# Third edge stage of a graph network: recurrences in one DVE instruction, layouts turned by ScalarE, float32r one-hot products

## The chip, the core and the metric

The kernel runs on one core of a Trainium2 chip. The core has five engines that run their own instruction streams and meet at semaphores: TensorE (PE in the profile, with its weight loads as PEld), VectorE (DVE), ScalarE (ACT), GpSimd (POOL) and SyncE (SP). The metric is device time in microseconds (us) of one execution; lower is better.

## The reference

Four graph layers follow each other on 12,500 nodes and 400,000 edges that are sorted by `dst`; after each, the layer's output is added to x and a layer norm taken. The change concerns the edge part of the fourth:

```python
row, col = edge_index[0], edge_index[1]            # src, dst
m = jnp.concatenate([x[row], x[col], edge_attr], axis=1)   # 64 + 64 + 32
h = jnp.maximum(m @ W1 + b1, 0.0)                  # 32 wide
h = jnp.maximum(h @ W2 + b2, 0.0)
h = h @ W3 + b3
s = jax.ops.segment_sum(h, col, num_segments=n)
...
agg_max = jax.ops.segment_max(h, col, num_segments=n)
```

The node part then takes mean and maximum through three more layers. Since the first product is linear, `m @ W1 + b1` is y[src] + z[dst] + edge_attr @ W1e, with y and z made once per node.

## The kernel before

The program is a row of stages, each a block in which every engine has its own stream; `edges_01`, `nodes_01`, `edges_2`, `nodes_2`, `edges_3`, `nodes_3`, with `fix_rows` after each edge stage. The order is written out by hand: each engine's code is a loop over tiles, and it waits for counts of semaphores. Nothing is scheduled by a planner.

`edges_3` gives each of the 128 partitions 3125 consecutive edges. A tile is SL3 = 16 edges per partition with 32 features each, 512 elements per partition; NS3 = 4 tiles make a turn c, 48 turns (CHUNKS3) and four tail tiles of 16, 16, 16 and 5 edges make 196 tiles. Tile n has number q = 0 to 3 in its turn. For each tile:

ScalarE (`load`) starts the transfers of the edge attributes `ea` and of `zs`, in which z stands only at the first edge of each run of equal dst. GpSimd fetches y[src] into `yg`, one indirect transfer (`gather`, line 141) for each of the 16 columns. Two columns are left out: column HOT3 = 4 of each tile comes from a one-hot product on TensorE, and column 8 of tile 1 of each turn is fetched row by row by SyncE (`row_tile`, `fetch_rows`). Before the gathers of a tile GpSimd waits that the tile four before has left `yg` (`pre`).

DVE (`spread_z`, line 2206) spreads z along the edges: 16 dependent steps, each a product with `same` (1 where an edge has the dst of the one before) and an addition. TensorE turns `ea` (line 2058), multiplies with W1e (2066), and adds `zx` and `yg` through products with the identity (2076, 2078); it waits for `got`, the landing of the gathers, ahead of these. ScalarE takes the ReLU (2152), TensorE multiplies with W2 (2085), ScalarE again (2165), TensorE with W3 (2092). DVE (`aggregate`) then runs two recurrences over the 16 edges, a sum (2223) and a maximum (2225), 32 steps per tile that write `run`; SyncE stores `run` to R3 in HBM (`store`).

The one-hot column: the table of y lies on 128 partitions with 98 rows each. `next_key` gives a key per edge, TensorE spreads it (`spread_key`, 2098), DVE compares it with 14 places (`one_hots`, 2237), and `find` (2105) multiplies 14 one-hot matrices by the table's blocks of 7 rows, each in three bf16 parts: 42 products of 224 columns. `pick` takes the right one of 7 (2240, 2243, 2244). These run one, two and three tiles ahead. `prepare` makes the three parts once (2260 to 2263).

DVE's order per tile, before:

```python
spread_z(c + (q + 1) // NS3, (q + 1) % NS3, SL3)
for work, m in ((pick, 1), (one_hots, 2), (next_key, 3)):
    if within(*after(c, q, m)):
        work(*after(c, q, m))
aggregate(c, q, SL3)
v.wait_ge(run_ready, NS3 * c + q + 1)
meta(c + 1, q)
```

Of the kernel before, what the change touches and what calls it, by code (L numbers as in the profile page):

```python
# [4 lines left out]
F32 = mybir.dt.float32  # L5
BF16 = mybir.dt.bfloat16
I32 = mybir.dt.int32
# [61 lines left out]
HOT3 = 4  # L69
# [1053 lines left out]
def fix_rows(nc, k, n, sets, maxima, spent=None):  # L1123
# [3 lines left out]
    with ExitStack() as ctx:  # L1127
# [6 lines left out]
        moved, pe_steps, v_steps = (ctx.enter_context(nc.semaphore(f"{s}{n}")) for s in ("fix_moved", "fix_pe", "fix_v"))  # L1134
        psT, psM = k.ps[0:MSG, 3, 0:P], k.ps[:, 4, 0:MSG]
# [67 lines left out]
def nodes_01(nc, k, ins):  # L1203

    with ExitStack() as ctx:
# [3 lines left out]
        def sem(name):  # L1209
# [34 lines left out]
                             "root", "x_new", "x2T_ready", "xh_ready", "parts_ready", "tab_made", "tab_ready", "ubs", "ub_ready"))  # L1244
        Y = k.Y.rearrange("(p b r) f -> p b (r f)", p=P, b=NB)
# [225 lines left out]
def edges_2(nc, k, ins):  # L1471
# [301 lines left out]
    fix_rows(nc, k, 2, ((k.R2, D),), False)  # L1773
# [147 lines left out]
def edges_3(nc, k, ins):  # L1921

    with ExitStack() as ctx:
# [7 lines left out]
        ea = sb("ea", [P, NS3, W])  # L1931
        zs = sb("zs", [P, NS3, W])
        zx = sb("zx", [P, NS3, W])
        yg = sb("yg", [P, NS3, W])
        run = sb("run3", [P, NS3, SL3, 2 * MSG])
        eaT = sb("eaT", [P, LANES, W])
        h1 = sb("h1", [P, LANES, W])
        h2 = sb("h2", [P, LANES, W])
        idx = sb("idx3", [P, NS3, SL3], I32)
        same = sb("same3", [P, NS3, SL3])  # L1940
        anew = sb("anew", [P, NS3, SL3])
# [4 lines left out]
        def by_rows(c, q):  # L1946
            return q == ROW_SLOT3 and not (isinstance(c, int) and c == CHUNKS3)

# [3 lines left out]
        idx_ready, turned, turned_c, pre, pre_r, mid, mid_r, fin, zready, run_ready, vsteps = (  # L1952
            sem(s) for s in ("idx_ready3e", "turned3", "turned_c3", "pre", "pre_r", "mid", "mid_r", "fin", "zready",
                             "run_ready3", "vsteps3"))
        ysb, y_rest = sb("ysb", [P, NB * MSG]), sb("y_rest", [P, NB * MSG])
        parts_y = [sb(f"y_part{i}", [P, NB * MSG], BF16) for i in range(3)]
        seq_i, place_i = sb("seq3_i", [P, HB2], I32), sb("place3_i", [P, HN], I32)
        seq, place = sb("seq3", [P, HB2]), sb("place3", [P, HN])
        hot_src, hot_key, hot_in = (sb(f"hot3_{s}", [P, NS3 * CHUNKS3]) for s in ("src", "key", "in"))
        key, mask = sb("key3", [P, 1]), sb("mask3", [P, HB2])  # L1960
        hot, picked = sb("hot3", [P, HN, P], BF16), sb("picked3", [P, HB2, MSG])
# [3 lines left out]
        psK, psP = k.ps[:, 1, 0:P], k.ps[:, 1, 2 * P:2 * P + HB2 * MSG]  # L1965
# [3 lines left out]
        LAST = CHUNKS3 - 1  # L1969

        def ps(stage, q):
            return k.ps[:, LANES * stage + (q % LANES if stage else 0), 0:W]
# [5 lines left out]
        def within(c, q):  # L1978
            return not (isinstance(c, int) and c >= CHUNKS3)

        def groups(steps):

            return [(4 * MSG * g, min(4, steps - 4 * g) * MSG) for g in range(-(-steps // 4))]

        def cuts(steps):

            return [(0, W, P)] if steps == SL3 else [(a, a + P, w) for a, w in groups(steps)]
# [4 lines left out]

        block = ctx.enter_context(nc.Block())

        @block.sync
        def _(sp):
            def store(c, q, steps=SL3):
                sp.wait_ge(run_ready, NS3 * c + q + 1)
                sp.dma_start(R3[:, bass.ds(c * CH3 + q * SL3, steps), :], run[:, q, 0:steps]).then_inc(stored[q], 16)
# [10 lines left out]
            sp.dma_start(ysb[:, :], k.ytab.rearrange("(p b) f -> p (b f)", p=P)).then_inc(y_loaded, 16)  # L2010
# [10 lines left out]
            for q, steps in enumerate(TAILS3):  # L2021
                store(CHUNKS3, q, steps)
            for q in range(NS3):
                sp.wait_ge(stored[q], 16 * (CHUNKS3 + (q < len(TAILS3))))

        @block.gpsimd
        def _(pool):
            pool.iota(seq_i[:, :], pattern=[[1, HB2]], base=0, channel_multiplier=0).then_inc(seqs_made, 1)
            pool.iota(place_i[:, :], pattern=[[1, HN]], base=0, channel_multiplier=HN).then_inc(seqs_made, 1)

            def slot(c, q, steps):
                hold(pool, idx_ready, NS3 * c + q + 1, k.passed)
                if not is_first(c):

                    hold(pool, pre, NS3 * c + q + 1 - NS3, k.passed)
                for t in range(steps):
                    if within(c, q) and t == HOT3 or by_rows(c, q) and t == ROW_AT3:
                        continue
                    gather(pool, yg[:, q, t * MSG:(t + 1) * MSG], k.ytab, idx[:, q, t:t + 1], got[q])

            def body(c):
                for q in range(NS3):
                    slot(c, q, SL3)

            turns(pool, CHUNKS3, body)
            for q, steps in enumerate(TAILS3):
                slot(CHUNKS3, q, steps)

        @block.tensor
        def _(pe):  # L2050
            def slot(c, q, steps):
                n, m = NS3 * c + q, q % LANES
                behind = lags(c, q, LANES)
                pe.wait_ge(loaded[q], 32 * c + 32)
                if lags(c, q, 1):
                    pe.wait_ge(turned_c, n)
                for a, w in groups(steps):
                    last = nc.tensor.transpose(ps(0, q)[0:w, a:a + P], ea[:, q, a:a + w], k.ident[:, :])
                last.then_inc(turned, 1)

                if behind:
# [546 lines left out]
```

## Time and profile before

| what | value |
|---|---|
| median of 3 runs | 12307.15 us |
| the 3 runs | 12224.36, 12307.15, 12311.1 us |
| span of the profiled execution | 12196.4 us |
| POOL busy over the span | 9127.5 us (75%) |
| DVE busy | 8544.8 us (70%) |
| PE busy | 6545.6 us (54%) |
| ACT busy | 1251.4 us (10%) |

The profiled execution has no time of its own beside its span; the lowest run is 28.0 us above that span and the median 110.8 us. Busy time on PE is modelled, since matmuls are pipelined. A share is a mean over all stages; each stage has its own limit, and `edges_3` lies from 8408 us to 12045 us, `fix_rows` included.

### The profile page before, as it was taken

The numbers are of one execution on the slowest core, as the hardware profiler recorded it, in microseconds if no ns is written. First come the engines' busy times: TensorE is split into PE (matmuls) and PEld (weight loads), VectorE is DVE, ScalarE is ACT, GpSimd is POOL, SyncE is SP. The second block draws the span as 40 slices with busy tenths as digits, with TensorE's granted clock in tenths as the row PEclk, the third lists the DMA queues.
The fourth block names the chain that finished last, engine by engine and source line by source line (L and its number), as shares of the span: only waits on it lengthen the run. The fifth ranks groups of instructions, "written<-read, shape, count | busy, mean of one in ns | idle before, by whom it ended". The sixth has DMA issues, their size and how long they took to land. (4 is left out here: it accounts for less than half of the span.)

```text
span 12196.4 us, 165302 instructions
## 1 busy us (share of the span) xinstructions
PE 6545.6 (54%) x32772; PEld 4143.4 (34%) x32772; DVE 8544.8 (70%) x24813; ACT 1251.4 (10%) x3613; POOL 9127.5 (75%) x9518
## 2 busy tenths in 40 slices
PE   2000011111110188888888888854776777777675
PEld 2000011111110043433333333423555555555554
DVE  8877467777753367777777777754777777777775
ACT  3111111111111151000000000000111111111111
POOL 7777777777777776777777777777777777777776
PEclk6555555555555598888888888866877777777776
DMA  6444444444444352222222223221222222222221
GB/s 169 123 117 117 114 128 116 118 118 116 118 119 116 91 176 81 68 76 68 76 72 68 76 68 76 72 60 47 78 71 69 71 69 71 76 71 71 69 71 49
DMA packets 752570, 1098.38 MB, mean 90 GB/s; under 512 B 270209, under 2 KB 373136, under 8 KB 750911
## 3 DMA queue, kind: packets, MB, share of 16 engines
q1 hardware_dynamic: 257925, 571.52, 13.2%
q0 software_dynamic: 314064, 291.39, 12.9%
q10 hardware_dynamic: 179944, 229.99, 6.6%
q14 instruction: 604, 4.94, 0.1%
q8 instruction: 33, 0.54, 0.0%
HBM read 539.04 MB, written 553.01 MB: 90 GB/s over the span
## 5 line engine op out<-in xcount | busy, mean ns | idle before, releaser
L141 POOL DMA_INDIRECT g<-in_edge_attr,idxs x3072 | 2946.3, 959 | 937.8 <-issue 857.9
L141 POOL DMA_INDIRECT yg<-ytab,idx x2885 | 2731.0, 947 | 880.0 <-issue 871.8
L141 POOL DMA_INDIRECT msg<-Y,idx x2775 | 2650.3, 955 | 847.7 <-issue 845.0
L1614 PE MATMUL ps<-x_part,hot 128*128 128x448 bf16 x10500 | 2213.7, 374 | 0.0
L614 DVE SCALAR_TENSOR_TENSOR run<-run,sameD 128x80 f32<-128x80 f32 x3072 | 906.4, 295 | 1316.7 <-DMA g<-in_edge_attr,idxs 875.6
L1614 PEld LDWEIGHTS ps<-x_part,hot 128*128 128x128 bf16 x10500 | 1057.1, 103 | 1308.5 <-issue 487.3
L1749 DVE SCALAR_TENSOR_TENSOR run<-run,same,msg 128x64 f32<-128x64 f32 x3125 | 891.5, 285 | 721.5 <-DMA msg<-Y,idx 613.8
L1003 PE MATMUL ps<-hot 128*98 128x128 bf16 x3072 | 373.1, 315 | 1811.3 <-DVE hot L721 1811.3
L2223 DVE SCALAR_TENSOR_TENSOR run<-run,same,ps 128x32 f32<-128x32 f32 x3125 | 774.3, 248 | 728.7 <-PE ps L2092 623.8
L1003 PEld LDWEIGHTS ps<-hot 128*98 128x98 bf16 x3072 | 332.7, 202 | 1851.9 <-DVE hot L721 1851.9
L2105 PE MATMUL ps<-y_part,hot 128*128 128x224 bf16 x8064 | 952.2, 286 | 12.1 <-DVE hot L2237 12.1
L2105 PEld LDWEIGHTS ps<-y_part,hot 128*128 128x128 bf16 x8064 | 871.1, 110 | 77.5 <-issue 12.3
L2206 DVE SCALAR_TENSOR_TENSOR zx<-zx,same,zs 128x32 f32<-128x32 f32 x3124 | 792.6, 254 | 132.5 <-DVE anew L2189 26.1
L618 DVE SCALAR_TENSOR_TENSOR runS<-runS,sameS,g 128x64 f32<-128x64 f32 x3072 | 850.7, 277 | 0.1
L2076 PE MATMUL ps<-ident,zx 128*128 128x128 f32 x1564 | 464.7, 395 | 552.1 <-DMA yg<-ytab,idx 530.3
L2225 DVE SCALAR_TENSOR_TENSOR run<-run,anew,ps 128x32 f32<-128x32 f32 x3125 | 756.7, 242 | 0.0
L1629 PE MATMUL ps<-W2r,rows_xT 64*128 64x512 f32 x1000 | 661.0, 793 | 16.4 <-DVE rows_xT L1677 16.4
L2076 PEld LDWEIGHTS ps<-ident,zx 128*128 128x128 f32 x1564 | 368.7, 289 | 706.4 <-issue 370.8
L342 PE MATMUL ps<-ident,X 128*128 128x128 f32 x224 | 50.9, 421 | 905.0 <-DVE X L327 898.5
L1664 DVE TENSOR_TENSOR hot<-ps,place 128x1792 bf16<-128x1792 f32 x250 | 503.6, 2014 | 0.9 <-PE ps L1620 0.9
L1686 DVE TENSOR_REDUCE msg<-by_rel 128x64 f32<-128x1024 f32 x250 | 473.0, 1892 | 8.6
L2078 PE MATMUL ps<-ident,yg 128*128 128x128 f32 x1564 | 438.6, 378 | 0.0
(409 smaller groups left out, 9537.4 us busy)
## 6 DMA issues: line engine op xcount, KB each, us to landing
R<-run SPq DMA_DIRECT2D x390, 320.0 KB, 2.3
msg<-Y ACTq DMA_DIRECT2D x6400, 0.2 KB
msg<-Y SPq DMA_DIRECT2D x6400, 0.2 KB
R<-run SPq DMA_DIRECT2D x195, 512.0 KB
R<-run SPq DMA_DIRECT2D x124, 800.0 KB, 5.3
v<-in_edge_attr ACTq DMA_DIRECT2D x384, 256.0 KB
yg<-ytab SPq DMA_DIRECT2D x6144, 0.1 KB
RA<-runS SPq DMA_DIRECT2D x256, 256.0 KB, 2.9
```

The source lines that it names most:

```text
L141: eng.indirect_dma_start(out=out, out_offset=None, in_=table, in_offset=bass.IndirectOffsetOnAxis(ap=index, axis=0)).then_inc(sem, 16)
L614: s.done(v.scalar_tensor_tensor(out=run80[:, q, t], in0=p80, scalar=sameD[:, q, t:t + 1], in1=run80[:, q, t], op0=ALU.mult, op1=ALU.add))
L618: last = v.scalar_tensor_tensor(out=runS[:, q, t], in0=pS, scalar=sameS[:, q, t:t + 1], in1=g64[:, q, t], op0=ALU.mult, op1=ALU.add)
L1003: last = nc.tensor.matmul(k.ps[0:NB, which, 0:P], hot[:, i % 2, t, 0:NB], hot[:, i % 2, t, NB:], start=isinstance(c, int) and c == a and i ...
L1614: last = nc.tensor.matmul(psX[:, u, :], hot[:, u, i, :], part[:, i * HB2 * D:(i + 1) * HB2 * D], start=i == 0 and part is parts_x[0], stop ...
L1629: last = nc.tensor.matmul(psW[:, u * RELS * D + a:u * RELS * D + a + 512], rows_xT[:, u * P:(u + 1) * P], W[:, a:a + 512], start=True, sto ...
L1749: ins_ = v.scalar_tensor_tensor(out=run[:, q, t, :], in0=prev, scalar=same[:, q, t:t + 1], in1=msg[:, q, t, :], op0=ALU.mult, op1=ALU.add)
L2076: nc.tensor.matmul(ps(1, q)[0:w, g:g + P], zx[:, q, g:g + w], k.ident[:, :], start=False, stop=False)
L2105: last = nc.tensor.matmul(psP, hot[:, i, :], part[:, i * HB2 * MSG:(i + 1) * HB2 * MSG], start=i == 0 and part is parts_y[0], stop=i == HN ...
L2206: last = v.scalar_tensor_tensor(out=o, in0=p, scalar=same[:, q, t:t + 1], in1=zs[:, q, t * MSG:(t + 1) * MSG], op0=ALU.mult, op1=ALU.add)
L2223: s.done(v.scalar_tensor_tensor(out=run[:, q, t, 0:MSG], in0=p[:, 0:MSG], scalar=same[:, q, t:t + 1], in1=h, op0=ALU.mult, op1=ALU.add))
L2225: b = v.scalar_tensor_tensor(out=run[:, q, t, MSG:], in0=p[:, MSG:], scalar=anew[:, q, t:t + 1], in1=h, op0=ALU.add, op1=ALU.max)
```

## The change

All recurrences of `edges_3` become single instructions. For that the feature index is moved outside and the 16 edges inside (layout `f t` for `t f`), and `tensor_tensor_scan` runs through all 512 elements of a partition; at the first edge of each feature the factor is 0 (or -HUGE for the maximum), and the carry from the tile before is put into that element first. The layouts are turned by ScalarE: `put_z` writes `zp` from `zs`, `widen` writes the factors `same_x` and `anew_x` for all 32 features, `put_run` writes `run` from `sums`. TensorE writes the result of W3 straight into the new order. z and y are added on DVE (`add_z`, with the wait for the gathers), so TensorE has four identity products of `u` for eight of `zx` and `yg`. The one-hot products take float32r with the table in two parts (its top 20 bits and the rest) and 7 blocks of 14 rows: 14 products of 448 columns. PSUM banks and buffers are laid out anew: `eaT`, `h1`, `h2` have one buffer for two. GpSimd waits for `u_ready` in the place of `pre`. One column of 16 still comes from the one-hot product. At the front of the second `fix_rows`, GpSimd clears a range of semaphores, as in the first.

Core of the diff:

```diff
-HOT3 = 4
+HN3, HB3 = 7, 14
+HOT3 = (4,)
...
-    fix_rows(nc, k, 2, ((k.R2, D),), False)
+    fix_rows(nc, k, 2, ((k.R2, D),), False, k.node_sems)
...
         def _(sp):
-                sp.wait_ge(run_ready, NS3 * c + q + 1)
+                sp.wait_ge(run_put, NS3 * c + q + 1)
...
         def _(pool):
-                    hold(pool, pre, NS3 * c + q + 1 - NS3, k.passed)
+                    hold(pool, u_ready, NS3 * c + q + 1 - NS3, k.passed)
...
         def _(pe):
+            def slot(c, q):
+                n, m = NS3 * c + q, q % LANES
+                if lags(c, q, 1):
+                    pe.wait_ge(pre_r, n)
                 pe.wait_ge(turned_c, n + 1)
+                nc.tensor.matmul(psPre, k.W1e[:, :], eaT[:, :], start=True, stop=False)
+                pe.wait_ge(u_ready, n + 1)
+                for a in range(0, W, P):
+                    last = nc.tensor.matmul(psPre[:, a:a + P], u[:, m, a:a + P], k.ident[:, :], start=False, stop=a + P == W)
                 last.then_inc(pre, 1)
...
+                nc.tensor.matmul(psMid, k.W2e[:, :], h1[:, :], start=True, stop=True).then_inc(mid, 1)
+                if within(*after(c, q, 2)):
+                    find(*after(c, q, 2), 0)
...
+                for a in range(0, W, P):
+                    last = nc.tensor.matmul(psF[m][:, :, a // MSG:(a + P) // MSG], h2[:, a:a + P],
+                                            k.W3e[:, :].rearrange("k (t f) -> k f t", f=MSG), start=True, stop=True)
                 last.then_inc(fin, 1)
...
         def _(act):
+            def put_z(c, q):
...
+                act.copy(zp[:, m], zs[:, q, :].rearrange("p (t f) -> p f t", f=MSG)).then_inc(zp_ready, 1)
+            def widen(c, q):
...
+                act.copy(same_x[:, q, :, 1:], over(same[:, q, 1:], 1, MSG)).then_inc(wide_ready, 1)
+                act.copy(anew_x[:, q, :, 1:], over(anew[:, q, 1:], 1, MSG)).then_inc(wide_ready, 1)
+            def put_run(c, q):
...
+                act.copy(run[:, q].rearrange("p t (s f) -> p s f t", s=2), sums[:, m]).then_inc(run_put, 1)
...
         def _(v):
+            def spread_z(c, q):
...
+                    s.link(v.scalar_tensor_tensor(out=zp[:, m, :, 0], in0=zx[:, 1 - m, :, SL3 - 1], scalar=same[:, q, 0:1],
+                                                  in1=zp[:, m, :, 0], op0=ALU.mult, op1=ALU.add))
+                v.tensor_tensor_scan(out=flat(zx[:, m]), data0=flat(same_x[:, q]), data1=flat(zp[:, m]), initial=0.0,
+                                     op0=ALU.mult, op1=ALU.add).then_inc(spread_ready, 1)
+            def add_z(c, q):
...
+                v.wait_ge(got[q], 16 * (SL3 - left) * c + 16 * (steps_of(c, q) - (left if within(c, q) else 0)))
...
+                v.tensor_tensor(u[:, m].rearrange("p (t f) -> p t f", f=MSG), yg[:, q].rearrange("p (t f) -> p t f", f=MSG),
+                                zx[:, m].rearrange("p f t -> p t f"), ALU.add).then_inc(u_ready, 1)
+            def aggregate(c, q):
...
+                s.link(v.scalar_tensor_tensor(out=m0[:, :], in0=sums[:, 1 - m, 1, :, SL3 - 1], scalar=anew[:, q, 0:1],
+                                              in1=h[:, :, 0], op0=ALU.add, op1=ALU.max))
...
+                s.link(v.tensor_tensor_scan(out=flat(sums[:, m, 0]), data0=flat(same_x[:, q]), data1=flat(h), initial=0.0,
+                                            op0=ALU.mult, op1=ALU.add))
+                s.link(v.tensor_copy(h[:, :, 0], m0[:, :]))
+                v.tensor_tensor_scan(out=flat(sums[:, m, 1]), data0=flat(anew_x[:, q]), data1=flat(h), initial=-HUGE,
+                                     op0=ALU.add, op1=ALU.max).then_inc(run_ready, 1)
...
+                s.link(v.tensor_scalar(y_top, ysb.bitcast(I32), 12, 12, ALU.logical_shift_right,
+                                       ALU.logical_shift_left))
+                v.tensor_copy(parts_y[0][:, :], y_top.bitcast(F32)).then_inc(parts_done, 1)
+                v.tensor_tensor(parts_y[1][:, :], ysb, y_top.bitcast(F32), ALU.subtract).then_inc(parts_done, 1)
...
+            def slot(c, q):
+                add_z(c, q)
+                for i in range(HOTS3):
+                    for work, m in ((pick, 1), (one_hots, 2)):
+                        if within(*after(c, q, m)):
+                            work(*after(c, q, m), i)
+                if within(*after(c, q, 3)):
+                    next_keys(*after(c, q, 3))
+                if exists(*after(c, q, 1)):
+                    spread_z(*after(c, q, 1))
+                aggregate(c, q)
```

How the rows stand on DVE, first tile of the turn loop. Before (`zx` is the spread z, `run` the running sum and maximum; the pair 2223, 2225 comes 16 times per tile):

```order
L2206 SCALAR_TENSOR_TENSOR zx<-zx,same,zs 128x32 x16
...
L2240 TENSOR_TENSOR mask<-seq,hot_in 128x7
...
L2243 TENSOR_TENSOR picked<-ps,mask 128x224
L2244 TENSOR_REDUCE yg<-picked 128x32
...
L2237 TENSOR_TENSOR hot<-ps,place 128x1792
...
L2223 SCALAR_TENSOR_TENSOR run<-run,same,ps 128x32
L2225 SCALAR_TENSOR_TENSOR run<-run,anew,ps 128x32
```

The same tile on DVE now (rows 2231, 2264 and 2267 are the three scans, which the list names by a kindred operation; ISA and REGISTER_ALU rows left out):

```order
L2248 TENSOR_TENSOR u<-yg,zx 128x512
...
L2278 TENSOR_TENSOR mask<-seq,hot_in 128x14
...
L2282 TENSOR_TENSOR picked<-ps,mask 128x448
L2284 TENSOR_REDUCE yg<-picked 128x32
...
L2275 TENSOR_TENSOR hot<-ps,place 128x896
...
L2229 SCALAR_TENSOR_TENSOR zp<-zx,same,zp 128x32
L2231 SCALAR_TENSOR_TENSOR zx<-same_x,zp 128x512
...
L2262 SCALAR_TENSOR_TENSOR ps<-sums,same,ps 128x32
L2264 SCALAR_TENSOR_TENSOR sums<-same_x,ps 128x512
L2266 COPY ps<-m_3 128x32
L2267 SCALAR_TENSOR_TENSOR sums<-anew_x,ps 128x512
```

The 48 short rows of a tile have become three long ones, the addition of y and z stands first, and the spreading of z has moved from the front of the tile to just ahead of the aggregation.

On TensorE, the same tile before (`zx` and `yg` are added by identity products, four of each; the one-hot products of a later tile come last):

```order
L2066 MATMUL ps<-eaT,W1e 128x512
...
L2076 MATMUL ps<-ident,zx 128x128
L2078 MATMUL ps<-ident,yg 128x128
...
L2085 MATMUL ps<-h,W2e 128x512
L2092 MATMUL ps<-W3e,h 128x128 x4
...
L2098 MATMUL ps<-ident,key 128x128
L2105 MATMUL ps<-y_part,hot 128x224 x42
```

And now:

```order
L2095 MATMUL ps<-eaT,W1e 128x512
L2098 MATMUL ps<-ident,u 128x128 x4
L2103 MATMUL ps<-h,W2e 128x512
...
L2086 MATMUL ps<-y_part,hot 128x448 x14
...
L2110 MATMUL ps<-W3e,h 128x32x4 x4
```

The one-hot products have moved from behind the tile's last product to between W2 and W3.

## Rows read from the trace of the kernel before

**Rows 1.** First line of the profile's page

```profile
span 12196.4 us, 165302 instructions
```

**Rows 2.** Waits of POOL from 8200 us: total us, times, longest us

```profile
POOL yg L141 <- issue: 871.8, 2859, 0.3
...
POOL yg L141 <- PE ps L2078: 7.3, 24, 0.3
```

**Rows 3.** A thousand us of the stage: length, busy us of PE, PEld, DVE, ACT, POOL, clock

```profile
10000.00:11000.00 1000.00, 711.43 (x4117) 564.65 (x4118) 747.97 (x2984) 105.92 (x216) 755.75 (x802) 0.78 0.26 71
```

**Rows 4.** Groups by line in the stage: busy us, mean ns, idle before, releaser

```profile
L141 POOL DMA_INDIRECT yg<-ytab,idx x2885 | 2731.0, 947 | 880.0 <-issue 871.8 <-PE ps L2078 7.3 <-ACT idx L2132 0.8
...
L2206 DVE SCALAR_TENSOR_TENSOR zx<-zx,same,zs 128x32 f32<-128x32 f32 x3124 | 792.6, 254 | 132.5 <-DVE anew L2189 26.1
L2223 DVE SCALAR_TENSOR_TENSOR run<-run,same,ps 128x32 f32<-128x32 f32 x3125 | 774.3, 248 | 728.7 <-PE ps L2092 623.8 <-issue 2.1
...
L2165 ACT ACTIVATE h<-ps,b2e 128x512 f32<-128x512 f32 (+1 forms) x197 | 134.6, 684 | 299.6 <-PE ps L2085 299.6
```

**Rows 5.** Groups by line on DVE in the whole run

```profile
L1673 DVE TENSOR_REDUCE rows_x<-picked 128x64 f32<-128x448 f32 x250 | 228.0, 912 | 8.6
...
L214 DVE TENSOR_TENSOR X<-X 128x512 f32<-128x512 f32 x136 | 94.1, 692 | 17.8 <-ACT X L254 13.4
```

**Rows 6.** Timeline of the stage's preparation: start us, length us

```profile
8429.80 3.43 DVE L2263 TENSOR_TENSOR y_part<-y_rest,y_part 128x3136 bf16<-128x3136 f32 x1
8430.19 3.85 POOL L141 DMA_INDIRECT yg<-ytab,idx  x1 [0.30 <-issue]
8433.26 2.02 DVE L2237 TENSOR_TENSOR hot<-ps,place 128x1792 bf16<-128x1792 f32 x1
8434.35 0.94 POOL L141 DMA_INDIRECT yg<-ytab,idx  x1 [0.30 <-issue]
```

**Rows 7.** Timeline of the last node stage

```profile
12124.65 0.62 DVE L1191 TENSOR_TENSOR sq<-y 128x448 f32<-128x448 f32 x1
12124.88 1.22 POOL L141 DMA_INDIRECT got<-R,nidx  x1 [0.30 <-issue]
```

**Rows 8.** Timeline of the third row fix

```profile
12040.55 0.41 DVE L1177 TENSOR_TENSOR_SCAN fix_run<-chain,fix_last 32x128 f32<-32x128 f32 x1
...
12041.10 0.28 DVE L1180 TENSOR_TENSOR fix_carry<-fix_run,joins 32x127 f32<-32x127 f32 x1
```

**Rows 9.** Timeline of two tiles on PE, the first at the lower clock

```profile
10003.55 0.80 PE L2076 MATMUL ps<-ident,zx 128*128 128x128 f32 x2 [5.95 <-DMA yg<-ytab,idx]
...
10006.70 0.63 PE L2078 MATMUL ps<-ident,yg 128*128 128x128 f32 x2
...
10008.11 2.05 PE L2085 MATMUL ps<-h,W2e 128*128 128x512 f32 x2 [0.78 <-ACT h L2152]
...
10011.02 2.05 PE L2092 MATMUL ps<-W3e,h 128*128 128x128 f32 x8 [0.87 <-ACT h L2165]
...
10023.57 1.10 PE L2085 MATMUL ps<-h,W2e 128*128 128x512 f32 x2 [0.78 <-ACT h L2152]
...
10025.54 1.13 PE L2092 MATMUL ps<-W3e,h 128*128 128x128 f32 x8 [0.87 <-ACT h L2165]
...
10028.55 4.19 PE L2105 MATMUL ps<-y_part,hot 128*128 128x224 bf16 x42
```

**Rows 10.** Timeline of the stage's end

```profile
12012.41 0.94 POOL L141 DMA_INDIRECT yg<-ytab,idx  x1 [0.30 <-issue]
...
12014.77 0.80 PE L2076 MATMUL ps<-ident,zx 128*128 128x128 f32 x2 [10.00 <-DMA yg<-ytab,idx]
...
12024.33 0.25 DVE L2223 SCALAR_TENSOR_TENSOR run<-run,same,ps 128x32 f32<-128x32 f32 x1 [13.43 <-PE ps L2092]
...
12034.73 0.20 DVE L2297 COPY tail<-run 128x64 f32<-128x64 f32 x1
```

**Rows 11.** Timeline of SP's queue, one turn

```profile
10024.17 48.68 SPq L163 DMA_DIRECT2D yg<-ytab  x128
```

More of the change, by code:

```diff
@@ L1978, in within, with exists, steps_of, by_rows @@
         def within(c, q):
[L1979 to L1987, printed above, removed]
+            return not isinstance(c, int) or c < CHUNKS3
+        def exists(c, q):
+            return within(c, q) or c == CHUNKS3 and q < TAILS
+        def steps_of(c, q):
+            return SL3 if within(c, q) else TAILS3[q]
+        def by_rows(c, q):
+            return q == ROW_SLOT3 and within(c, q)
         def lags(c, q, n):
             return not is_first(c) or q >= n
+        def turns_of(eng, body):
+            body(0)
+            with eng.Fori(1, LAST) as c:
+                body(c)
+            body(LAST)
         block = ctx.enter_context(nc.Block())
@@ L2042, in body, with turn @@
                 for q in range(NS3):
[L2043 removed]
+                    slot(c, q)
             turns(pool, CHUNKS3, body)
[L2046 to L2047 removed]
+            for q in range(TAILS):
+                slot(CHUNKS3, q)
         @block.tensor
         def _(pe):
[L2051 to L2053 removed]
+            def turn(c, q):
@@ L2129, in _ @@
+            for n in range(2):
+                for i in range(HOTS3):
+                    find(0, n, i)
+                spread_keys(0, n + 1)
+            turns_of(pe, body)
+            for q in range(TAILS):
+                slot(CHUNKS3, q)
         @block.scalar
@@ L2161, in slot @@
                 act.wait_ge(mid, n + 1)
-                if behind:
-                    act.wait_ge(fin, n + 1 - LANES)
-                for a, b, w in cuts(steps):
-                    last = act.activation(h2[0:w, m, a:b], ps(2, q)[0:w, a:b], ACT.Relu, bias=k.b2e[0:w, 0:1])
-                last.then_inc(mid_r, 1)
+                if lags(c, q, 1):
+                    act.wait_ge(fin, n)
+                act.activation(h2[:, :], psMid, ACT.Relu, bias=k.b2e[:, 0:1]).then_inc(mid_r, 1)
+                if exists(*after(c, q, 2)):
+                    widen(*after(c, q, 2))
@@ L2174, in _ @@
                 load(0, q)
-            turns(act, LAST, body)
-            body(LAST)
-            for q, steps in enumerate(TAILS3):
-                slot(CHUNKS3, q, steps)
+            for q in range(2):
+                put_z(0, q)
+                widen(0, q)
+            act.wait_ge(turned, 1)
+            act.copy(eaT[:, :], psT).then_inc(turned_c, 1)
+            turns_of(act, body)
+            for q in range(TAILS):
+                slot(CHUNKS3, q)
         @block.vector
```

360 lines of the change are left out of this document (168 added, 192 removed).

## The prediction

> **What bounds the kernel now.** I read the profile in four steps. First the span and the table by stretch: the stretch of the third edge stage (8408 to 12045 us) shows no engine full, DVE 75% and POOL 76% busy [rows 1, 3]. So the second step is what POOL waited for. Its 2885 gathers of y rows were preceded by 880.0 us of idle time, and 871.8 us of that is "issue" in 2859 pieces of at most 0.3 us; only 7.3 us are put down to another engine [rows 2, 4]. POOL therefore never stands: a gather takes 0.947 us and the next starts 0.305 us later, and (2731.0 + 880.0) / 2885 = 1.252 us per gather, times 2885, is the whole 3611 us. One tile has 2885 / 196 = 14.7 gathers, or 18.4 us. DVE, TensorE and ScalarE hide behind that pace. Third, the group of the same gathers says how much POOL could win at most: undisturbed ones last 0.944 us, and 2731.0 - 2885 x 0.944 = 7.6 us is all that lies above it [rows 4]. Fourth, the timeline, for what makes a gather long; that is where this prediction is decided.
>
> **What the change leaves alone.** The gathers: 59 of the first four tiles, then 15, 14, 15, 15 per turn, 53 at the end, in both kernels. One column of 16 comes from the one-hot product as before. So everything that the change takes off DVE comes off an engine with slack: 3124 steps of zx (0.254 us each, 792.6 us) and the 6250 steps of the aggregation (the first half of them 774.3 us) go [rows 4], and the expected gain from that is 0, bounded by the 7.6 us above. What is late next is the same gather.
>
> **What the change adds on DVE, and why POOL can feel it.** The timeline shows when a gather gets long. A DVE subtraction of two SBUF operands ran from 8429.80 to 8433.23; the gather that began at 8430.19 lasted 3.85 us and ended 0.81 us after it. Right behind, a comparison of a PSUM operand with an SBUF one ran 2.02 us, and the gather that began in it, at 8434.35, took 0.94 [rows 6]. The small case is alike: a product of two SBUF operands, 448 wide, ran 12124.65 to 12125.27, and the gather of 12124.88 took 1.22 us, ending 0.83 us after it [rows 7]. So a gather reads SBUF about 0.94 - 0.82 = 0.12 us after its start, and if DVE is then streaming two SBUF operands, it waits for the end of that instruction. How long DVE streams matters: the 3124 steps of zx have two SBUF operands too, but only 32 elements, and the gathers beside them average 0.947 us [rows 4].
>
> The Trainium skill (SBUF — State Buffer, Who interferes with whom) says that a DVE instruction with two SBUF inputs contends with a GpSimd instruction that reads SBUF, which agrees with the 3.85 us gather. The same section infers that tensor_tensor does not stall descriptor generation, since that needs only the write interface; the 3.85 and 1.22 us gathers speak against it. By that inference the sum below would be +5 us instead of +115.
>
> Now the added instructions, per tile, in the order of the new DVE rows:
> The addition u = yg + zx is 512 wide, with both operands in SBUF. The nearest row is 0.692 us [rows 5]; 512 against 448 elements cost 0.07 us more, so 0.15 us are fixed and 0.54 us stream. Its second operand is read with a stride; a reduction that also reads with a stride took 0.912 us for 448 elements [rows 5], 1.7 ns each, which would make 0.87 us. I take 0.54, as the row of the same operation, and keep 0.87 for the range.
> The recurrence of z becomes one instruction, 512 wide, both operands in SBUF. A scan of 128 elements took 0.41 us where 127 elements of an ordinary operation took 0.28 [rows 8]. With 0.15 us fixed that is 2.05 ns per element, so 512 stream for 1.05 us and the instruction lasts 1.2 us.
> The aggregation becomes two scans of 1.2 us each. Their second operand is in PSUM, like that of the harmless 2.02 us comparison, so for POOL they cost 0. For DVE they replace 32 steps.
> The pick is 448 instead of 224 wide and the one-hots 896 instead of 1792: about +0.6 us and -1.0 us of DVE time, with PSUM operands, and cost POOL 0.
>
> What a streaming time w costs POOL depends on where it falls in the 1.25 us from gather to gather. If no read falls into it, nothing; at most w; on average over all positions w x w / (2 x 1.25). That is 0.54 x 0.54 / 2.5 = 0.12 us for the addition and 1.05 x 1.05 / 2.5 = 0.44 us for the scan: 0.56 us per tile, times 196, is 110 us. The position is not free: the addition starts when the tile's last gather has landed. Before, TensorE started 2.36 us after the start of that gather (12012.41 to 12014.77) [rows 10], just ahead of the second gather start after it, at 2.50. A start there catches that gather nearly from its beginning; 0.1 us later it misses it. The scan follows 3.7 to 4 us later, by the durations above. So I cannot say which, and take the average. Bounds: 0, and (0.87 + 1.05) x 196 = 376 us; I do not believe the upper one, since the landing scatters.
>
> **The rest, one sentence each.** ScalarE gains per tile a turn of z, two copies that widen the factors, and the copy of the sums, some 2150 elements beside 0.684 us for a 512-wide ReLU [rows 4], hence about 3 us of 18.4 on an engine that was 11% busy [rows 3]: 0, hidden by the gathers. TensorE drops four identity products and swaps 42 bf16 products for 14 in float32r: 0 if these run as fast per column as bf16 (rival below). DVE now waits for the landing of the gathers itself, where TensorE did; behind that wait stand the tile's pick, one-hots, z scan and aggregation, and their readers on TensorE and ScalarE had to wait for the same landing before: 0. POOL now waits for the addition of four tiles ago instead of the products of four tiles ago: 55 us of slack, 0. SP's store now follows ScalarE's copy, so the 48.68 us list of row fetches starts some 1.5 us later [rows 11]; it has to be done within the 73.7 us of a turn, so 0, and if the cover went, it would be 25 us away. The preparation has three long DVE instructions for four; the 7.6 us that they cost POOL now may go or stay: 0. The range of semaphores that POOL clears in front of the second row fix is one instruction: 0 to 0.3 us.
>
> The end of the stage is on the path. There DVE must finish the aggregation of the last full tile before it adds the short one. Before, that aggregation began at 12024.33 and the last copy was at 12034.73 [rows 10]. Now it starts about 1.1 us earlier (1.9 us of identity products less, an addition of 0.7 more) and takes 0.28 + 0.28 + 1.2 + 0.2 + 1.2 = 3.2 us, to 12026.4; then addition 0.7, four identity products 1.9, ReLU 0.7, 2.05, ReLU 0.8, 2.05 (the products by [rows 9]), aggregation 3.2: 12037.8 and a copy to the store layout, about 1 us. Against 12034.73 that is +4, with a store waiting for ScalarE: **+5 us**.
>
> Sum: 110 + 5 = +115 us on the span of 12196.4, or 12311. The median of the runs, 12307.15, lies 110.8 us above that span and the lowest, 12224.36, 28.0; I add the 115 to the median: **12422 us**, 0.93% more.
>
> **Rivals.**
> The instructions never hold POOL. If the scan reads so slowly that gathers get in between, or the positions miss each other, only the tail is left: 12312. For: the steps of zx leave no mark. Against: the 3.85 us gather. Chance 0.18.
> They meet unkindly. If the scan begins just behind a gather's start in most tiles, 0.7 to 1.2 us are lost per tile, +140 to +235 and the tail: 12450 to 12550. For: the position is set by the landing, hence alike in most tiles. Chance 0.30.
> TensorE's products take the lead (slower): a tile's chain is now serial through DVE: addition, identity products, ReLU, W2, the one-hot products, W3, aggregation with the next factors, next addition. At the 1.2 GHz level, in us: 0.75 + 1.9 + 0.7 + 2.05 + 2.05 + 3.7 = 11.2 (eight pairs of identity products ran from 10003.55 to 10007.33, four stay), at the 2.4 GHz level 0.75 + 0.95 + 0.7 + 1.10 + 1.13 + 3.7 = 8.3 [rows 9], plus the products of 14 x 448 = 6272 columns. At the rate of the bf16 row (9408 columns in 4.19 us) that is 2.8 us, double at the low level: chain 11.1 or 16.8, below 18.4. At the rate of float32 (512 columns in 1.10 us) it is 13.5 us: chain 21.8, and 3.4 x 196 = +670: 12980. It decides from products longer than 10 us at the high level, or 7.2 at the low one. Chance 0.06. The Trainium skill (FP8 and Floating Point Precision, TensorE Precision Notes) describes four passes for true FP32 and a reduced form that only truncates, which speaks for the short price; no run here shows float32r.
>
> **How the numbers follow.** Forecast as summed, 40 to 123 us more: 0.42. 1% is 123 us, about what a measurement of this kernel tells from no change (its runs are 0.7% apart). Within 1% also lies the first rival: 0.60 together. Slower by over 1%: the second and third and a little more, 0.37. Faster by over 1% has no mechanism, as POOL can win 8 us at most; 0.03 for the scatter of runs. The range: from a run like the lowest of before with 46 us on top, 12270, to the unkind case's upper end, 12560; float32r at the float32 price stays out.
>
> **What would show it.** Right: 2885 gathers again, their mean up from 0.947 to about 0.985 us (110 / 2885 more), one or two per tile long and ending about 0.8 us behind a DVE addition or the z scan; DVE well below 75% busy; POOL still idle on "issue" alone; the gathers beside the two aggregation scans at 0.94. Wrong: gathers at 0.947, which leaves 12312; a scan far from 1.2 us; or POOL waiting for the addition, which would mean the chain is longer than 18.4 us.

## The result, and the profile after

| | before | after |
|---|---|---|
| median of 4 runs | 12265.76 us | 12388.96 us |
| the 4 runs | 12219.53, 12224.36, 12307.15, 12311.1 | 12347.75, 12347.95, 12429.97, 12430.86 |
| span of the profiled execution | 12196.4 us | 12345.9 us |

The ratio is 1.012 (95% interval 1.0082 to 1.0159): slower by 1.2%, where 0.93% was forecast. The ratio is estimated from all runs; the medians themselves differ by 123.2 us, or 1.0%, where 115 us were forecast. The runs of either kernel fall into two groups about 85 us apart; group against group the change costs 126 and 121 us. A later set of runs gave 12319.26 against 12198.13 us, +121.1 (the first experiment below).

The groups of the stage in the profile after: busy us, mean ns of one, idle before them and its releaser (line numbers are 2 higher in the gathers, more elsewhere).

```profile
L143 POOL DMA_INDIRECT yg<-ytab,idx x2885 | 2856.0, 990 | 880.5 <-issue 870.6 <-DVE u L2248 9.5 <-ACT idx L2139 0.5
...
L2231 DVE TENSOR_TENSOR_SCAN zx<-same_x,zp 128x512 f32<-128x512 f32 x196 | 240.0, 1225 | 6.7
L2264 DVE TENSOR_TENSOR_SCAN sums<-same_x,ps 128x512 f32<-128x512 f32 x196 | 239.1, 1220 | 6.7
...
L2275 DVE TENSOR_TENSOR hot<-ps,place 128x896 fp32r<-128x896 f32 x192 | 207.4, 1080 | 0.0
...
L2169 ACT COPY run<-sums 128x1024 f32<-128x1024 f32 x196 | 376.8, 1923 | 460.0 <-DVE sums L2267 460.0
```

The gathers answer to [rows 4]: as many, as much idle time, nearly all of it "issue", but 125.0 us more busy, 0.990 instead of 0.947 us each. DVE lost its 9374 short steps and is busy less, and that is worth nothing. The same thousand us as in [rows 3] (length, busy us of PE, PEld, DVE, ACT, POOL, clock, DMA share, GB/s):

```profile
10000.00:11000.00 1000.00, 610.42 (x2098) 459.98 (x2097) 452.00 (x781) 305.42 (x420) 765.06 (x771) 0.73 0.24 68
```

DVE fell from 748 to 452 us, and POOL began 31 instructions fewer and was busy longer. Its waits in the whole run (total us, times, longest us), first answering to [rows 2], then the third row fix:

```profile
POOL yg L143 <- issue: 870.6, 2853, 0.3
...
POOL fix_rows L143 <- ACTq L1129: 24.9, 1, 24.9
```

Of the 149.5 us between the two spans, 125.6 lie in the stretch of the gathers (3610.4 to 3736.0 us) and 6.8 in that last wait (18.1 before); 17.5 arose ahead of the stage's first gather, and -0.4 behind. That first gather starts at 8409.2 us before and 8426.7 us now, but in the kernels of the experiments, whose code up to there is that of the changed kernel, between 8404.5 and 8443.0 us; so those 17.5 can't be put down to the change. The repeat, +121.1 us with gathers 121.2 us longer, has the cost without them.

The timeline shows which gathers are long. Start us, length us; a z scan with the gather beside it, the first of the two aggregation scans between two gathers, and an addition with the gather beside it:

```profile
9999.25 1.22 DVE L2231 TENSOR_TENSOR_SCAN zx<-same_x,zp 128x512 f32<-128x512 f32 x1
9999.85 1.38 POOL L143 DMA_INDIRECT yg<-ytab,idx  x1 [0.31 <-issue]
...
10006.55 0.95 POOL L143 DMA_INDIRECT yg<-ytab,idx  x1 [0.30 <-issue]
10007.13 1.22 DVE L2264 TENSOR_TENSOR_SCAN sums<-same_x,ps 128x512 f32<-128x512 f32 x1
10007.80 0.95 POOL L143 DMA_INDIRECT yg<-ytab,idx  x1 [0.30 <-issue]
...
10032.90 1.02 DVE L2248 TENSOR_TENSOR u<-yg,zx 128x512 f32<-128x512 f32 x1 [2.71 <-DMA yg<-ytab,idx]
10033.00 1.75 POOL L143 DMA_INDIRECT yg<-ytab,idx  x1 [0.31 <-issue]
```

The z scan ends at 10000.47 and the gather begun in it 0.76 us later; the addition ends at 10033.92 and its gather 0.83 us later. The gather begun inside an equally long scan with a PSUM operand took 0.95. The hold falls on a moment about 0.12 us after a gather's start, called its read below; that POOL is then reading the row numbers in `idx` is an argument, and the traces show only when a gather is held. Sorted by the DVE instruction that each overlaps most, the gathers spend, above 0.946 us each, 59.1 us beside the z scan, 57.3 beside the addition, 6.0 beside the pick behind the addition, 2.8 and 2.3 beside two long instructions of the preparation, and next to nothing elsewhere.

### The profile page after: what moved, and what is told of

Read it like the earlier page. It is cut to its first block and busy times, and to the rows that moved or that the text cites. A ratio compares the mean times of both kernels' runs of the same rounds, so it can differ in the third digit from the quotient of the medians.

```text
span 12345.9 us, 145197 instructions
## 1 busy us (share of the span) xinstructions
PE 6281.7 (51%) x25811; PEld 3842.6 (31%) x25838; DVE 7551.3 (61%) x17007; ACT 2011.6 (16%) x4394; POOL 9263.2 (75%) x9518
## 5 line engine op out<-in xcount | busy, mean ns | idle before, releaser
L143 POOL DMA_INDIRECT yg<-ytab,idx x2885 | 2856.0, 990 | 880.5 <-issue 870.6
L2098 PE MATMUL ps<-ident,u 128*128 128x128 f32 x1568 | 401.5, 437 | 1203.8 <-DVE u L2248 1203.8
L2086 PE MATMUL ps<-y_part,hot 128*128 128x448 f32 x2688 | 949.0, 521 | 9.2 <-DVE hot L2275 9.2
L2260 DVE SCALAR_TENSOR_TENSOR m<-sums,anew,ps 128x32 f32<-128x32 f32 x196 | 52.3, 267 | 1265.3 <-PE ps L2110 1265.3
L2086 PEld LDWEIGHTS ps<-y_part,hot 128*128 128x128 f32 x2688 | 723.2, 269 | 274.1 <-issue 200.0
L2098 PEld LDWEIGHTS ps<-ident,u 128*128 128x128 f32 x1568 | 344.4, 324 | 1368.8 <-DVE u L2248 1368.3
L2248 DVE TENSOR_TENSOR u<-yg,zx 128x512 f32<-128x512 f32 x196 | 201.9, 1030 | 677.7 <-DMA yg<-ytab,idx 645.1
L1582 ACT COPY idx<-rel_i 128x25 int32 (+1 forms) x125 | 26.6, 213 | 3339.6 <-issue 2714.2
L2103 PE MATMUL ps<-h,W2e 128*128 128x512 f32 x392 | 400.4, 1125 | 152.4 <-ACT h L2176 152.4
```

What stands on the lines that cost most here:

```text
L143: eng.indirect_dma_start(out=out, out_offset=None, in_=table, in_offset=bass.IndirectOffsetOnAxis(ap=index, axis=0)).then_inc(sem, 16)
L2086: last = nc.tensor.matmul(psP[i], hot[:, i, b, :], part[:, b * HB3 * MSG:(b + 1) * HB3 * MSG], start=b == 0 and part is parts_y[0], stop=b ...
L2098: last = nc.tensor.matmul(psPre[:, a:a + P], u[:, m, a:a + P], k.ident[:, :], start=False, stop=a + P == W)
L2103: nc.tensor.matmul(psMid, k.W2e[:, :], h1[:, :], start=True, stop=True).then_inc(mid, 1)
```

## The experiments

**Theory 1:** POOL's gather waits while DVE streams two SBUF operands, and the time moves with the sum of those waits. **Rival 2:** any DVE instruction of that length does it. **Rival 3:** ScalarE's new strided copies or TensorE's products do it. "Changed" below is the kernel after; each time is the median set against that of the kernel before, run beside it. The gathers are those of one profiled execution, and the ratio is estimated from all runs, so the columns need not agree to the last microsecond.

| kernel | gathers busy, us against 2731.0 | time, us against before | ratio, 95% interval |
|---|---|---|---|
| changed, again | +121.2 | +121.1 | 1.0092, 1.0062 to 1.0121 |
| zp in PSUM | +64.0 | +63.6 | 1.0054, 1.0037 to 1.0070 |
| zx in PSUM | +86.0 | +93.2 | 1.0081, 1.0050 to 1.0111 |
| both in PSUM | +2.9 | +9.3 | 0.9996, 0.9979 to 1.0012 |
| addition not turned | +63.6 | +76.0 | 1.0075, 1.0048 to 1.0103 |
| scan more behind z, SBUF | +105.9 | +122.2 | 1.0106, 1.0074 to 1.0137 |
| scan more behind z, PSUM | +102.1 | +125.5 | 1.0100, 1.0068 to 1.0131 |
| scan more alone, SBUF | +219.1 | +209.3 | 1.0165, 1.0140 to 1.0191 |
| scan more alone, PSUM | +74.9 | +90.5 | 1.0068, 1.0043 to 1.0093 |
| two one-hot columns | 2693 gathers | -64.0 | 0.9944, 0.9926 to 0.9961 |
| two columns, zp and zx in PSUM | 2693 gathers | -112.7 | 0.9914, 0.9885 to 0.9943 |
| the same, indices first | 2693 gathers | -117.6 | 0.9913, 0.9884 to 0.9941 |

In the nine rows with 2885 gathers the time follows the gathers' busy time within 24 us.

**The changed kernel again.** No edit.

> The changed kernel once more, on the chip of the runs beside it: 1.0100 to 1.0105 of the kernel before if the gathers' +125 us are the whole difference (about +125 us); gathers of 0.990 us.

12319.26 us against 12198.13: +121.1, where about +125 was expected.

**The scan's data operand in PSUM.**

```
-        zp, zx = (sb(s, [P, LANES, MSG, SL3]) for s in ("zp", "zx"))
+        zx = sb("zx", [P, LANES, MSG, SL3])
+        zp = [k.ps[:, b, 0:W].rearrange("p (f t) -> p f t", t=SL3) for b in (5, 7)]
```

> The changed kernel with one thing other: the data operand of the z scan (zp) lies in two PSUM banks instead of SBUF, so that the scan streams one SBUF operand (same_x) and one PSUM operand; psF gets a single bank. Theory 1 (a gather is held while DVE streams two SBUF operands): the 59.6 us that gathers beside the z scan took above 0.944 us go, those beside the addition (57.7 us) stay; mean gather 0.990 -> about 0.969 us, time about 60 us below the changed kernel, i.e. about +60 us on the kernel before. Rival 2 (the length of the scan holds POOL, wherever its operands lie): gathers stay at 0.990 us, +120 us. Rival 3 (ScalarE's strided copies or TensorE's products hold POOL): 0.990 us, +120 us.

12258.22 us, +63.6. The groups of that kernel:

```profile
L143 POOL DMA_INDIRECT yg<-ytab,idx x2885 | 2795.0, 969 | 880.7 <-issue 868.0 <-DVE u L2249 11.9 <-ACT idx L2140 0.8
...
L2232 DVE TENSOR_TENSOR_SCAN zx<-same_x,ps 128x512 f32<-128x512 f32 x196 | 239.2, 1220 | 6.7
L2249 DVE TENSOR_TENSOR u<-yg,zx 128x512 f32<-128x512 f32 x196 | 202.7, 1034 | 614.8 <-DMA yg<-ytab,idx 564.5 <-DMA yg<-ytab 49.2 <-DVE same L139 1.0
```

The scan is as long as in the changed kernel, TensorE does the same work, ScalarE copies the same elements, and the gathers beside the scan are at 0.946 us; those beside the addition still cost 53.7 us. This agrees with Theory 1 and speaks against Rival 2 and against TensorE's products. ScalarE's copy of z now goes to PSUM too, so for that copy Rival 3 is left to the next run, in which it writes to SBUF as before.

**The addition's second operand in PSUM.** The same edit with zx in place of zp.

> The changed kernel with one thing other: the result of the z scan (zx) lies in two PSUM banks, so that the addition u=yg+zx streams one SBUF operand and one PSUM operand, while the scan still streams two SBUF operands; psF gets a single bank. Theory 1: the 57.7 us of the gathers beside the addition go, the 59.6 us beside the scan stay; mean gather about 0.970 us, about 58 to 64 us below the changed kernel. Rivals 2 and 3: gathers stay at 0.990 us, time that of the changed kernel (+120 us on the kernel before).

12287.85 us, +93.2: the addition's cost went as expected, but the total gave back only half. The groups:

```profile
L143 POOL DMA_INDIRECT yg<-ytab,idx x2885 | 2817.0, 976 | 879.9 <-issue 878.2 <-DVE u L2249 1.2 <-ACT idx L2140 0.5
...
L2232 DVE TENSOR_TENSOR_SCAN ps<-same_x,zp 128x512 f32<-128x512 f32 x196 | 243.5, 1242 | 6.7
L2249 DVE TENSOR_TENSOR u<-yg,ps 128x512 f32<-128x512 f32 x196 | 134.8, 688 | 690.4 <-DMA yg<-ytab,idx 652.5 <-DMA yg<-ytab 37.4 <-DVE same L139 0.4
```

No gather beside the addition is long any more, with ScalarE's copies as they were, so Rival 3 fails for the addition. But the same z scan now costs 88.5 us instead of 57 to 59. The addition is 0.34 us shorter, so the scan behind it starts earlier relative to the gathers. Measured from the scan's start, the next gather's read (0.12 us after its start) comes 0.71 to 1.04 us later in 8 of 10 tiles of the changed kernel and about 0.2 us later in the median here, so POOL waits longer for the scan's end. One tile of the changed timeline above shows 0.72; one here shows 0.21:

```profile
10008.32 1.23 DVE L2232 TENSOR_TENSOR_SCAN ps<-same_x,zp 128x512 f32<-128x512 f32 x1
10008.41 1.89 POOL L143 DMA_INDIRECT yg<-ytab,idx  x1 [0.30 <-issue]
```

**Both in PSUM**, in one bank each, with a small copy that carries zx's last column to SBUF.

```
+        zp = [k.ps[:, b, 0:W].rearrange("p (f t) -> p f t", t=SL3) for b in (5, 5)]
+        zx = [k.ps[:, b, 0:W].rearrange("p (f t) -> p f t", t=SL3) for b in (7, 7)]
...
+                    s.link(v.tensor_copy(zlast[:, :], zx[1 - m][:, :, SL3 - 1]))
```

> Both operands moved: zp and zx each in one PSUM bank, psF in one bank, a copy of 128x16 or 128x32 elements more in each tile to carry zx's last column to SBUF. Theory 1: both costs go, mean gather back to 0.947 us, time 118 to 125 us below the changed kernel, i.e. within 15 us of the kernel before. Rivals 2 and 3: gathers 0.990 us, +120 us. If only the sum of e1 and e2 is missed by more than 20 us, the single banks have made a new wait, which would show as POOL waiting for DVE.

12203.96 us: the pace of the kernel before, with all the rest of the change in place. Of the 9.3 us that are left, 2.9 lie in the gathers and 6.0 in the wait of the third row fix (24.1 us, 18.1 before).

```profile
L143 POOL DMA_INDIRECT yg<-ytab,idx x2885 | 2733.9, 948 | 880.5 <-issue 876.3 <-DVE u L2252 3.7 <-ACT idx L2141 0.5
...
L2235 DVE TENSOR_TENSOR_SCAN ps<-same_x,ps 128x512 f32<-128x512 f32 x196 | 240.8, 1228 | 6.8
L2252 DVE TENSOR_TENSOR u<-yg,ps 128x512 f32<-128x512 f32 x196 | 134.8, 688 | 612.8 <-DMA yg<-ytab,idx 553.4 <-DMA yg<-ytab 56.8 <-DVE same L139 2.5
```

**The addition without the turn.**

```
-                v.tensor_tensor(u[:, m].rearrange("p (t f) -> p t f", f=MSG), yg[:, q].rearrange("p (t f) -> p t f", f=MSG),
-                                zx[:, m].rearrange("p f t -> p t f"), ALU.add).then_inc(u_ready, 1)
+                v.tensor_tensor(u[:, m], yg[:, q], flat(zx[:, m]), ALU.add).then_inc(u_ready, 1)
```

> The changed kernel in which the addition reads zx as it lies, in one run of 512 elements, and not turned from (f t) to (t f): it leaves out the turning, so that u adds elements of other places; everything else is the same work. It prices the strided read. Theory 1 with the cost growing as the square of the streaming time: the addition takes 0.69 us instead of 1.03, and the 57.7 us of gathers beside it fall to about 23 us: mean gather 0.978 us, about 35 us below the changed kernel. If the strided read itself, not its length, were what holds POOL: all 58 us go. If the addition doesn't hold POOL: no change.

12270.67 us, 45 us below the changed kernel on like terms (+76.0 against +121.1).

```profile
L143 POOL DMA_INDIRECT yg<-ytab,idx x2885 | 2794.6, 969 | 880.0 <-issue 872.8 <-DVE u L2248 4.9 <-ACT idx L2139 2.4
...
L2248 DVE TENSOR_TENSOR u<-yg,zx 128x512 f32<-128x512 f32 x196 | 138.2, 705 | 672.9 <-DMA yg<-ytab,idx 626.8 <-DMA yg<-ytab 45.7 <-DVE same L139 0.5
```

The addition takes 0.705 us, as the prediction had it, so the other 0.33 us are the strided read from SBUF; with the strided operand in PSUM it takes 0.688. Gathers beside the addition and the pick behind it cost 27.6 us (23 expected), and those beside the z scan 38.3, because the scan moved once more.

**A scan more right behind the z scan**, with two SBUF operands and, as its twin, with one in PSUM.

```
+                s.link(v.tensor_tensor_scan(out=k.ps[:, 5, 0:W], data0=flat(same_x[:, q]), data1=flat(anew_x[:, q]), initial=0.0,
+                                            op0=ALU.mult, op1=ALU.max))
```

> The changed kernel with one scan of 512 elements more in each tile on DVE, right behind the z scan, both data operands in SBUF, its result written to a PSUM bank that nothing reads. Theory 1: it costs POOL what the z scan costs, 0.30 us a tile by the trace of the changed kernel (0.44 us as the prediction had it): 196 x 0.30 to 0.44 = +60 to +87 us on the changed kernel, +180 to +210 us on the kernel before. If what counts is other traffic than DVE's: 0 on the changed kernel.

> The same scan more as in the run with two SBUF operands, at the same place and as long, but its second data operand lies in the PSUM bank that it writes (one SBUF operand). Theory 1: nothing, gathers as in the changed kernel (mean 0.990 us), +120 us on the kernel before. Rival 2 (any DVE instruction of that length holds POOL): +60 to +87 us on the changed kernel, as in the run with two SBUF operands.

12318.45 and 12321.73 us, both at the changed kernel's time: Theory 1 had priced the first one wrongly, and the pair told nothing apart. The timeline of the one with two SBUF operands shows why:

```profile
10018.56 1.23 DVE L2231 TENSOR_TENSOR_SCAN zx<-same_x,zp 128x512 f32<-128x512 f32 x1
...
10019.17 1.37 POOL L143 DMA_INDIRECT yg<-ytab,idx  x1 [0.32 <-issue]
...
10019.70 1.21 DVE L2255 TENSOR_TENSOR_SCAN ps<-same_x,anew_x 128x512 f32<-128x512 f32 x1
...
10020.84 0.94 POOL L143 DMA_INDIRECT yg<-ytab,idx  x1 [0.30 <-issue]
```

The gather held by the z scan goes on where that scan ends and the second begins. The next gather reads at 10020.96, and the second scan ended at 10020.91. A hold sets POOL's beat to the end of the scan; the next read comes about 1.25 us later, so an instruction of 1.21 us fits in between whatever it reads.

**A scan more, alone**: the same two forms, placed behind the aggregation, where DVE otherwise waits for the tile's last gather.

```
                 if exists(*after(c, q, NS3)):
                     meta(c + 1, q)
+                if exists(*after(c, q, 1)):
+                    p = after(c, q, 1)[1]
+                    s.link(v.tensor_tensor_scan(out=k.ps[:, 5, 0:W], data0=flat(same_x[:, p]), data1=flat(anew_x[:, p]), initial=0.0,
+                                                op0=ALU.mult, op1=ALU.max))
```

> The changed kernel with one scan of 512 elements more in each tile, both data operands in SBUF, placed alone: behind the two aggregation scans, where DVE waits for the tile's last gather, and not right behind the z scan (there a held gather was aligned with the first scan's end, and the second scan fitted between two reads). Theory 1: beside it gathers are held from 0 to 1.1 us a tile by where the reads fall in it, 0.45 us at even spread: +87 us on the changed kernel (bounds 0 and +215). If the operands' place doesn't count: the same as its twin with one operand in PSUM.

> The same scan more at the same place and as long, its second data operand in the PSUM bank that it writes. Theory 1: the gathers beside it stay at 0.947 us, time within 10 us of the changed kernel. Rival 2 (any DVE instruction of that length holds POOL): as its twin with two SBUF operands, about +87 us.

12407.4 and 12288.58 us: 119 us between two kernels that differ in where one operand of an equally long scan lies. The groups with two SBUF operands, then with one:

```profile
L143 POOL DMA_INDIRECT yg<-ytab,idx x2885 | 2950.1, 1023 | 880.7 <-issue 872.9 <-DVE u L2248 7.3 <-ACT idx L2139 0.5
L2331 DVE TENSOR_TENSOR_SCAN ps<-same_x,anew_x 128x512 f32<-128x512 f32 x195 | 241.2, 1237 | 0.1
```

```profile
L143 POOL DMA_INDIRECT yg<-ytab,idx x2885 | 2805.9, 973 | 880.6 <-issue 864.5 <-DVE u L2248 15.6 <-ACT idx L2139 0.5
...
L2331 DVE TENSOR_TENSOR_SCAN ps<-same_x,ps 128x512 f32<-128x512 f32 x195 | 239.9, 1230 | 0.1
```

And a gather beside each, SBUF first:

```profile
10014.70 1.34 DVE L2331 TENSOR_TENSOR_SCAN ps<-same_x,anew_x 128x512 f32<-128x512 f32 x1
10015.29 1.49 POOL L143 DMA_INDIRECT yg<-ytab,idx  x1 [0.30 <-issue]
```

```profile
10000.95 1.22 DVE L2331 TENSOR_TENSOR_SCAN ps<-same_x,ps 128x512 f32<-128x512 f32 x1
10001.00 0.95 POOL L143 DMA_INDIRECT yg<-ytab,idx  x1 [0.30 <-issue]
```

The scan with two SBUF operands costs 104.2 us of gathers beside itself and 88 us of time on the changed kernel (87 expected); the other one costs nothing, and Rival 2 is gone. So is Rival 3, as ScalarE and TensorE do the same in both. The gathers of the two kernels differ by 144.2 us, more than the 104.2: the rest lies beside the addition, the pick and the z scan, whose places move with the edit. The kernel with one SBUF operand is even 31 us faster than the changed one (expected: within 10): there the gathers beside the addition cost 20.4 instead of 53.7 us, and those beside the z scan 45.5 instead of 57.0. Why its additions meet fewer gathers was not settled.

**Two one-hot columns per tile.**

```
-HOT3 = (4,)
+HOT3 = (4, 12)
```

> The changed kernel with two steps of each tile of 16 taken from one-hot products instead of one: about 192 gathers fewer, 14 products (5.2 us), one hot (1.08 us), one picked (0.63 us) and one reduce (0.92 us) more a tile. If POOL's row of gathers is the bound: 192 x 1.29 us = about 250 us less, less some 10 us for gathers held by the added DVE work: 230 to 250 us below the changed kernel, about 110 to 130 us below the kernel before. If TensorE's chain of a tile (11.5 us busy now, 16.7 us then, beside waits of 1 to 2 us) passes POOL's 17.6 us: less, 100 to 200 us below the changed kernel.

12132.2 us, 185 below the changed kernel on like terms (-64.0 against +121.1): faster than both, but short of the 230. The number fits the case of TensorE's chain (100 to 200), yet the reason is another.

```profile
L143 POOL DMA_INDIRECT yg<-ytab,idx x2693 | 2719.0, 1010 | 821.5 <-issue 814.5 <-DVE u L2248 6.4 <-ACT idx L2139 0.5
```

POOL still waits for nothing but "issue", so TensorE's chain is not the reason. The gathers average 1.010 us: the added DVE work moved the z scan to another place in POOL's beat, as its timeline shows.

```profile
10014.65 1.23 DVE L2231 TENSOR_TENSOR_SCAN zx<-same_x,zp 128x512 f32<-128x512 f32 x1
10014.91 1.72 POOL L143 DMA_INDIRECT yg<-ytab,idx  x1 [0.30 <-issue]
```

The read falls 0.38 us into the scan here (about 0.4 or 0.7 us in most tiles), and the gathers beside it cost 121.6 us.

**Two columns and both operands in PSUM**, and then the same with ScalarE's copy of the indices ahead of its copy of z.

```
+        psT, psPre, psMid = k.ps[:, 0, 0:W], k.ps[:, 2, 0:W], k.ps[:, 0, 0:W]
+        zp = [k.ps[:, b, 0:W].rearrange("p (f t) -> p f t", t=SL3) for b in (4, 4)]
+        zx = [k.ps[:, b, 0:W].rearrange("p (f t) -> p f t", t=SL3) for b in (7, 7)]
```

> Two steps of each tile from one-hot products, and zp and zx in one PSUM bank each (psMid shares psT's bank, psF has one bank). Theory 1: the sum of the two, -240 us and -118 us on the changed kernel: about 12030 us, 230 us below the kernel before. If the single banks make TensorE or DVE late for the next tile: above that by the wait, which would show as POOL or TensorE waiting for DVE.

> The kernel with two one-hot steps a tile and zp and zx in PSUM, with ScalarE's copy of the next indices put ahead of the copy of z, which waits for the z scan. There POOL waited 139 us for that copy. If POOL's row of gathers is the bound once it has its indices: up to 139 us less, about 11950 us. If TensorE's chain of a tile (746 of 1000 us busy) is next: POOL then waits elsewhere (for DVE's addition), and the time stays within 40 us of 12083.

12083.51 and 12080.52 us, the fastest here, 0.9% below the kernel before, but the first is 53 us above the 12030 expected, and the second is lower by 3 us and not by 139. The gathers' group of the first:

```profile
L143 POOL DMA_INDIRECT yg<-ytab,idx x2693 | 2547.5, 946 | 934.5 <-issue 795.0 <-ACT idx L2141 139.5
```

Its waits of POOL and of TensorE (total us, times, longest us):

```profile
POOL yg L143 <- ACT idx L2141: 139.0, 86, 3.4
...
PE ps L2112 <- ACT h L2188: 464.9, 167, 4.1
```

The gathers are undisturbed at 0.946 us, but POOL now waits for ScalarE's index copy, and putting that copy first changed little (117.5 us remain). TensorE waits 465 us for ScalarE's second ReLU, 5.2 us in the changed kernel. In ScalarE's order that ReLU stands behind the copy of z, which waits for the single bank; whether a second bank would free it was not tried.

## Why the prediction held, and where it missed

**The bound** was read rightly: POOL's row of gathers set the time in every kernel with 2885 of them, and 296 us less of DVE in a thousand were worth nothing.

**The mechanism** held: a gather waits while DVE streams two SBUF operands, with one operand in PSUM it does not. Taking the two operands away gave the time of before; a scan more with two SBUF operands, placed alone, cost 88 us.

The Trainium skill (SBUF — State Buffer, Who interferes with whom) names the contention of a two-input DVE instruction with a GpSimd instruction that reads SBUF, and the trace agrees. By its inference that tensor_tensor leaves descriptor generation alone, the addition would have cost nothing; for these indirect transfers the 1.75 us gather beside it, and the 57 us in 196 tiles, decide against that.

**Two terms of the sum were mis-sized, and their errors partly cancelled.** The z scan was taken as 0.44 us a tile, 87 us, and costs 59.1. The addition was taken as 0.12 us a tile, 23 us, and costs 57.3, or 63 with the pick behind it. Together 110 forecast, 122 measured with the pick: that the sum came so near is in part luck.

**For the addition the step that failed is its length.** It was taken as 0.69 us and takes 1.03, since the strided read is not free; the 1.7 ns per element of the reduction [rows 5], which the prediction kept for the range only, was the better row. The even spread of positions did no harm here: with 0.87 us of streaming it gives 0.30 us a tile, 59 us, and for the addition without the turn it gave 23 where 27.6 were measured.

**For the z scan the step that failed is the even spread.** Its length was right (1.2 forecast, 1.225 measured), and it is 1.22 to 1.24 us long in every kernel, yet with two SBUF operands it cost 0.20 us a tile beside the shorter addition, 0.30 in the changed kernel, 0.45 with zx in PSUM and 0.62 with two one-hot columns. Its place in POOL's beat is not free, for the addition ahead of it sets the place. In the changed kernel the scan starts 4.06 us after the addition (median). Where the addition held a gather, in 93 of 194 tiles, the beat began anew at its end, and the first read falls 0.71 to 0.73 us into the scan; in most of the other tiles it falls 0.9 to 1.05 us into it. Both are late in the scan, so the hold is short. With zx in PSUM no addition holds a gather: the scan starts 3.73 us after the addition, about three beats, and the first read falls 0.21 us into the scan, as it falls 0.19 us into the addition (medians). The prediction said that the position is not free and took the average; that one hold places the next was not in its sum.

**The rest.** The products ran at the short price: the 14 in the timeline took 5.18 us, at a granted clock of 0.64 from 10019.1 to 10024.4 us, hence mostly at the 1.2 GHz level, for which 5.6 were forecast (25 at the price of the W2 product in the line above them). TensorE did not take the lead. The timeline on PE:

```profile
10018.08 2.05 PE L2103 MATMUL ps<-h,W2e 128*128 128x512 f32 x2 [0.78 <-ACT h L2176]
10019.14 5.18 PE L2086 MATMUL ps<-y_part,hot 128*128 128x448 f32 x14
```

The stage's end cost 6.8 us (5 forecast). The last copy to the store layout takes 1.92 us where about 1 was put down. POOL's wait for the addition stayed hidden: the idle time ahead of the gathers is the same 880 us. The preparation costs POOL 5 us above the usual, against 7.6: nothing, as forecast.

## What to carry to other kernels

Where POOL's chain of indirect transfers sets the time, the price of a DVE instruction like these is not its busy time but how long it makes a transfer wait while it streams two SBUF operands; putting one operand in PSUM took that price away at the same length. One SBUF operand alone is no safe sign: see the conversion in the last section. What one such instruction costs depends on where the reads fall in it, so read that place from the timeline, and expect it to move with an edit ahead of it. A held gather restarts the beat at the end of what held it, so a second such instruction right behind, shorter than the beat, is free.

## What the runs showed that was not expected

A strided second operand from SBUF lengthens a 512-wide addition from 0.705 to 1.03 us; from PSUM, with the same stride, it takes 0.688 us. A scan of 512 elements takes 1.20 to 1.24 us in the mean wherever its operands lie.

Two SBUF operands are not the only thing that holds a gather. In the preparation of the kernel before, a conversion of one SBUF operand, 3136 elements of fp32 to bf16, held one as well: the gather lasted 2.34 us and ended 0.82 us after the conversion.

```profile
8422.69 1.78 DVE L2260 CAST y_part<-ysb 128x3136 bf16<-128x3136 f32 x1
8422.95 2.34 POOL L141 DMA_INDIRECT yg<-ytab,idx  x1 [0.30 <-issue]
```

The changed kernel's preparation has such a conversion too, once in the stage, so it adds little here; no experiment separates what makes a one-operand instruction hold a gather.
